# State-space recurrence of a decoder layer: the context's low part in two operations, one unit of eight summed without pairs, and keys' last products ahead of the sums

### What does this kernel compute?

```python
def step(h, inp):                       # over t; B=8 batches, d_inner=1024, 16 states
    dt_t, B_t, C_t, x_t = inp
    dA = jnp.exp(A * dt_t[..., None])
    h = h * dA + (x_t * dt_t)[..., None] * B_t[:, None, :]
    y = jnp.einsum('bdn,bn->bd', h, C_t)
    return (h, y)
...
y = ys.swapaxes(0, 1) + xb * D
out = y * silu(z)
...
kh = (k @ Wk + bk)                      # k = v = ctx_512, 8 x 750 x 256, in the attention
vh = (v @ Wv + bv)
```

### What does the change do?

A unit that is the last of its batch is no longer paired: TensorE sums all its 16 items, four in each part. The context's low part becomes two operations of one half each, one ahead of the new batch's first product with C and one behind it; the counts of its semaphore follow. In even units keys' last products (the third of `keys_values`) come ahead of the third part of the sums instead of behind it.

```diff
-        ITEMS = NS - PAIRS
-        FIRST_OF = (0, 4, 7, 10, 14)
+        FIRST_OF = {True: (0, 4, 7, 10, 14), False: (0, 4, 8, 12, 16)}
...
+        def in_pairs(u):
+            return u % CC != CC - 1
...
             def load_ctx(b):
-                sp.wait_ge(ctx_split, b)
+                sp.wait_ge(ctx_split, CK * b)
...
-            def low_context(b):
-                pool.wait_ge(ctx_high, b + 1)
-                if b >= 1:
-                    pool.wait_ge(v_mm, NC * b)
-                nc.gpsimd.tensor_tensor(cxl[:, :, 0:CTX], cxT, cxh[:, :, 0:CTX].bitcast(F32), ALU.subtract).then_inc(ctx_split, 1)
+            def low_context(b, k):
+                if k == 0:
+                    pool.wait_ge(ctx_high, b + 1)
+                    if b >= 1:
+                        pool.wait_ge(v_mm, NC * b)
+                nc.gpsimd.tensor_tensor(cxl[:, k, 0:CTX], cxT[:, k], cxh[:, k, 0:CTX].bitcast(F32), ALU.subtract).then_inc(ctx_split, 1)
...
                 if u % CC == 0 and b >= 1:
-                    low_context(b)
+                    low_context(b, 0)
...
                     if u == 0 and k == 0:
-                        low_context(0)
-                if u < UNITS - 1:
+                        low_context(0, 0)
+                    if u % CC == 0 and k == 0:
+                        low_context(b, 1)
+                if in_pairs(u):
                     pool.wait_ge(hc_done, NSEG * (u + 1))
...
                 if part == 3:
-                    pe.wait_ge(paired, u + 1)
-                for n in range(FIRST_OF[part], FIRST_OF[part + 1]):
-                    ins = nc.tensor.matmul(yps[:, u % 2, 0:L], ident[:], hc[:, u % 2, :, n], start=(n == 0), stop=(n == ITEMS - 1))
+                    if in_pairs(u):
+                        pe.wait_ge(paired, u // CC * (CC - 1) + u % CC + 1)
+                for n in range(FIRST_OF[in_pairs(u)][part], FIRST_OF[in_pairs(u)][part + 1]):
+                    ins = nc.tensor.matmul(yps[:, u % 2, 0:L], ident[:], hc[:, u % 2, :, n], start=(n == 0), stop=(n == FIRST_OF[in_pairs(u)][4] - 1))
...
                     if u % CC == 0 and third == 2:
-                        pe.wait_ge(ctx_split, b + 1)
+                        pe.wait_ge(ctx_split, CK * (b + 1))
...
                     if k == 0 and u >= 2:
                         sums(u - 2, 3)
+                    if k == 3 and u >= 1 and u % 2 == 0:
+                        keys_values(u, k - 1)
                     if k >= 1 and u >= 1:
                         sums(u - 1, k - 1)
-                    if k >= 1 and u >= 1:
+                    if k >= 1 and u >= 1 and not (k == 3 and u % 2 == 0):
                         keys_values(u, k - 1)
```

More of the change, by code:

```diff
@@ L763, in load_next_stage @@
                     sp.wait_ge(fill_done, NSEG * CC * last)
-                    sp.wait_ge(ctx_split, B)
+                    sp.wait_ge(ctx_split, CK * B)
                     sp.wait_ge(hc_done, NSEG * CC * last)
@@ L899, in high_context @@
                     act.wait_ge(v_mm, NC * b)
-                    act.wait_ge(ctx_split, b)
+                    act.wait_ge(ctx_split, CK * b)
                 nc.scalar.activation(cxh[:, :, 0:CTX], cxT, ACT.Copy).then_inc(ctx_high, 1)
```

### What did one profiled run look like?

One profiled execution on the slowest core, in us unless ns is written; L12 is line 12 of the kernel. 1 busy time (PEld: TensorE's weight loads), 2 busy tenths in 40 slices (PEclk: granted clock), 3 DMA queues, 4 the chain that ended last, 5 costly groups with the idle time before them and its releaser, 6 DMA issues. The chain is left out here.

```text
span 2524.3 us, 39402 instructions
## 1 busy us (share of the span) xinstructions
PE 2371.5 (94%) x14296; PEld 1965.9 (78%) x14296; DVE 1461.9 (58%) x2060; ACT 1232.0 (49%) x2663; POOL 1412.6 (56%) x1023
## 2 busy tenths in 40 slices
PE   6999899999999999879999999898999999999997
PEld 5867578899888986547667766765889999999996
DVE  7904599999999994446666766663532232212322
ACT  4335288878788863325444454442533333323332
POOL 2413389999999993355566566662170170007586
PEclk9999999999999999989999999999999999999999
DMA  4326777667776674465545645631540040002323
GB/s 114 113 65 207 244 239 216 186 199 210 204 206 187 205 212 121 128 154 126 126 112 135 142 118 126 155 94 55 181 151 30 33 163 20 31 17 100 106 78 108
DMA packets 233848, 341.93 MB, mean 135 GB/s; under 512 B 35199, under 2 KB 161799, under 8 KB 232661
## 3 DMA queue, kind: packets, MB, share of 16 engines
q1 hardware_dynamic: 214981, 286.22, 40.3%
q0 software_dynamic: 14624, 50.40, 6.3%
q10 hardware_dynamic: 4080, 3.18, 0.5%
HBM read 212.08 MB, written 127.65 MB: 135 GB/s over the span
## 5 line engine op out<-in xcount | busy, mean ns | idle before, releaser
L994 DVE TENSOR_TENSOR_SCAN s_h<-s_decay,s_ub 128x928 f32<-128x928 f32 x256 | 528.1, 2081 | 10.3 <-PE s_ub L1026 3.0
L1039 PE MATMUL s_yps<-s_hc,identity 128*128 128x224 f32 x1764 | 379.1, 355 | 13.8 <-POOL s_hc L851 13.8
L2268 DVE TENSOR_TENSOR e_hl<-e_ps,e_hh 128x256 fp32r<-128x256 f32 x256 | 108.0, 424 | 485.5 <-ACT e_ps L2345 483.2
L910 ACT ACTIVATE s_decay<-s_dt,s_A 128x224 f32<-128x224 f32 x1024 | 388.1, 472 | 0.0
L1385 DVE TENSOR_REDUCE t_nmax<-t_ps 112x1 fp32r<-112x752 f32 x256 | 240.3, 939 | 232.2 <-PE t_ps L1711 232.0
L2344 ACT ACTIVATE e_hh<-e_ps,e_b 128x256 fp32r<-128x256 f32 x256 | 121.8, 476 | 483.8 <-PE e_ps L2381 483.3
L1342 POOL TENSOR_TENSOR t_part<-t_pT 125x672 f32<-125x672 f32 x128 | 206.8, 1616 | 260.6 <-ACT t_pT L1616 257.9
L1039 PEld LDWEIGHTS s_yps<-s_hc,identity 128*128 128x128 f32 x1764 | 316.3, 191 | 16.1 <-POOL s_hc L851 15.3
L1616 ACT ACTIVATE t_pT<-t_ps 125x448 f32<-125x448 f32 x384 | 180.9, 545 | 253.3 <-PE t_ps L1737 253.1
L851 POOL TENSOR_TENSOR s_hc<-s_h,carry 128x896 f32<-128x896 f32 x128 | 247.3, 1944 | 29.6 <-DVE s_h L994 20.6
L851 POOL TENSOR_TENSOR s_hc<-s_h,s_Cc 128x896 f32<-128x896 f32 x128 | 247.0, 1944 | 22.3 <-DVE s_h L994 20.0
(11 more groups left out here) (266 smaller groups left out, 5178.6 us busy)
## 6 DMA issues: line engine op xcount, KB each, us to landing
s_ut<-ut_d SPq DMA_DIRECT2D x192, 128.0 KB, 3.3
carry<-in_L_ffn_We POOLq DMA_DIRECT2D x24, 1024.0 KB, 5.8
t_k<-kh_d SPq DMA_DIRECT2D x64, 375.0 KB, 6.4
xs_d<-s_zero SPq DMA_DIRECT2D x30, 512.0 KB, 3.6
ut_d<-a_x SPq DMA_DIRECT2D x31, 448.0 KB, 5.5
kh_d<-s_kh SPq DMA_DIRECT2D x32, 375.0 KB, 2.9
kl_d<-s_kl SPq DMA_DIRECT2D x32, 375.0 KB, 3.0
v_d<-s_v SPq DMA_DIRECT2D x48, 250.0 KB
```

The costliest lines, as they stand in the source:

```text
L910: ins = nc.scalar.activation(decay[:, u % 2, :, n, 2:SLOT], dts[:, u % 2].rearrange("p (s t) -> p s t", s=NSEG), ACT.Exp, scale=A[:, u % C ...
L994: nc.vector.tensor_tensor_scan(h[:, k].rearrange("p n t -> p (n t)"), decay[:, u % 2, k].rearrange("p n t -> p (n t)"), ub[:, s % 2, AT:AT ...
L1039: ins = nc.tensor.matmul(yps[:, u % 2, 0:L], ident[:], hc[:, u % 2, :, n], start=(n == 0), stop=(n == ITEMS - 1))
```

### How long did it take before?

| what | value |
|---|---|
| median of three runs | 2529.48 us (2523.59 to 2535.98) |
| profiled execution, its own time | 2525.96 us |
| its span | 2524.3 us |
| busy in the span: PE, DVE, ACT, POOL | 2371.5, 1461.9, 1232.0, 1412.6 us |
| first and last start of products with C (the recurrence's stage) | 328.7 and 967.6 us |
| scans (L994) | 256, 528.1 us busy, 2081 ns each |
| TensorE's sums (L1039) | 1764 records, 379.1 us busy |

### What was predicted before the run?

VectorE was taken to bound the recurrence (busy 78.88 of 81 us); 3 us from fills at seven boundaries and some 2 us from keys made 5 us less, 2525 us, with 2517 to 2533 us in 8 of 10 cases.

### Faster or slower?

Change in run time: -0.36%.

| what | before | after |
|---|---|---|
| median, 15 runs each | 2528.89 us | 2516.71 us |
| lowest and highest | 2520.59 to 2535.98 us | 2512.03 to 2530.07 us |
| ratio after / before | | 0.9964, 95% interval 0.9948 to 0.9981 |
| profiled execution, its own time | 2525.96 us | 2524.33 us |
| its span | 2524.3 us | 2522.7 us |

The kernel became faster by 0.36%, about 9 us: the means of the 15 runs are 2528.1 and 2519.1 us, while the medians are 12.2 us apart. The two profiled executions differ by only 1.6 us, since the one of after was a long one of its fifteen: its attention stage, which the change does not touch, took 814.0 us and that of before 804.4 (from the last scan's start to the experts' first product). What the change did has to be read inside the recurrence.

A forecast was written before the change was run, and what follows sets the result against it.

The forecast's parts named there:

- VectorE's idle time as the ceiling: Recurrence stage: the change can give back only VectorE's waits, 7.1 us for fills and 3.1 for keys, 10.2 us in all.
- seven boundaries at about 0.4 us of fills: Batches' first units: GpSimd about 0.8 us earlier, TensorE's 1.76 us wait about 1 us, fills' gain 3 us in all.
- Keys' order gives some 2 us: Keys' last products ahead of sums of about 1.7 us: high part ready earlier, most of VectorE's 3.1 us wait goes.
- One more fixed part for the low part in two, 0.36 us: GpSimd at a batch's first unit: cutting the context's low part in two costs one operation's fixed part, about 0.36 us.
- The added products fill up the wait: TensorE's two more products in the sums, 0.8 to 0.9 us, fall ahead of its wait for GpSimd; nothing of them shows.
- The rival: After a boundary TensorE, at 96%, sets the pace; added products cost seven times 0.85 us, 2535 us; no separate chance given.

### Why the time fell by more than forecast

**What was forecast.** 5 us less, from a better ending of GpSimd's work at each batch's first unit (3 us) and from keys ready earlier by their own new order (2 us), with 2517 to 2533 us as the range. Measured: a median of 2516.71 us, 0.3 us under the range's lower end, and by the ratio of 0.9964 (interval 0.9948 to 0.9981) 9 us less. The way was forecast rightly, but nearly half of the gain in the recurrence came through the clock, which the forecast did not have.

**The main cause.** It is the pairs left out. At a batch's first unit GpSimd was late by its 1.14 us of pairs on top of 3.14 us of low part, and TensorE, which has hardly any slack in this stage, stood still for 1.8 us, seven times. With the last unit's pairs left out, and nothing else, the recurrence went from 640.7 to 630.0 us and every batch to 78.6 us, as with the whole change (630.7 and 630.0 us in two traces). Timed, this part alone gained about 4.6 us (ratio 0.9982, interval 0.9964 to 1.0), which agrees with the whole change within the noise and does not prove them equal. Two things go together in it, GpSimd's 1.14 us and TensorE's two more products, which take up part of the wait; no run parts them.

**VectorE's idle time as the ceiling: about held.** VectorE's waits for fills and for keys were 10.2 us before. Its scans waited for fills in a further row, which the forecast left out:

```profile
DVE s_h L994 <- PE s_ub L1026: 0.8, 3, 0.3
```

After, the waits for fills were gone, and one keys' wait of 1.6 us in the first units was left. The batches became 11.1 us shorter, a little more than the ceiling, and the stage 10.0 us, as its first units took 1.0 us longer. The forecast took half of this ceiling, and nearly all of it came.

**The step that failed: "seven boundaries at about 0.4 us of fills".** The boundaries, each the passage to a batch's first unit, were taken as alike, with the usual late fill of 0.4 us. That is what an undisturbed one cost: the first batch, whose row holds only a boundary's fills, became 0.44 us shorter. But ten waits of 7.1 us with a longest of 1.5 us already said that they were not alike. With the keys' wait two units later a boundary cost some 0.87 us, and three of the seven cost 2.5 us. Behind these TensorE's granted clock read 0.56 to 0.68 in the 3 us after the 1.8 us wait, the first sums took up to 3.06 us instead of 1.78, and VectorE stood for up to 1.5 us. With the wait filled by products whose result is not used, and GpSimd no earlier, the clock stayed at 1.00, no batch was long, and the stage took 636.3 us, 4.4 less than before. So of the 11.1 us by which the batches became shorter, about 7 x 0.44 = 3.1 us are fills (forecast 3), 7 x 0.43 = 3.0 us keys' waits (forecast 2), and about 3 x 1.65 = 5.0 us the clock (forecast nothing). The Trainium skill ("TensorE: Matmul & The Clock Gate", section "HAM oscillation — how this bites in real kernels") describes waits that send TensorE back to its lower clock, so that the next work starts slowly. The traces agree in kind, behind three, four, three and five of seven waits in the four traces that had them; but the waits in that section's kernel are of about 3 to 5 us, and here 1.7 to 1.9 us were enough.

**"Keys' order gives some 2 us": the size about held, the attribution not.** The change of order alone removed 0.43 us a batch, 3.0 us of the stage (637.7 us). But with the pairs left out alone, in the old order, these waits went as well: they were a late effect of the same lag, two units behind the boundary. In the whole change the order has nothing left to win in the recurrence.

**"One more fixed part for the low part in two, 0.36 us": too high.** Alone, the halves made TensorE's waits 1.89 to 1.93 instead of 1.76 to 1.81 us, and the stage took 645.5 us. Beside the pairs left out they show neither gain nor loss: 630.7 and 630.0 us with them, 630.0 without.

**"The added products fill up the wait": held.** Two more products in each of seven units keep TensorE busy for about 0.9 us a unit (eight records take 1.78 us), and no wait of VectorE came from it. The rival, that TensorE would pay for them in full and end at 2535 us, did not come: with the wait shortened to 0.25 us they stand where TensorE was idle.

**What stays open.** The attention behind took 797 to 817 us from trace to trace; its mean granted clock was 0.96 in the three shortest and 0.94 to 0.95 in the five others. Whether it gives back a part when the recurrence ends without falls, the runs do not settle. On average it was 11 us longer in the four traces without falls, and every timed gain is smaller than that of the recurrence in the traces: 9 us against 10 to 13 for the whole change, 4.6 against 11 to 13 with the pairs left out alone, 1.8 against 4 to 7 with the wait filled. But one trace with falls had 812.7 us as well, and the timed intervals are wide (5 to 13 us for the whole change).

### What carries over to other kernels?

Where two engines are both nearly full, look at the one place in a period where a third is late, and count the whole tail of that wait: late fills, waits two units further on, and the clock behind it. When the same wait costs 0.4 us in some periods and 1.5 us in others, look at the granted clock in the few us behind it before taking an average. Of a change in several parts, try each alone: here one part did all that the stage gained, and another alone gave nothing.

### What did the runs show of the hardware?

A standstill of TensorE of only 1.7 to 1.9 us, between stretches in which it was nearly always busy, lowered its granted clock to 0.55 to 0.72 in the mean of the 3 us from its next product on, in three to five of the seven cases of each of four traces; the eight records behind it took up to 3.1 us instead of 1.78. Which of the seven it was changed between two executions of the same program. With 1.7 us of products put into that gap and only 0.24 us of waiting left, seven of seven boundaries stayed at 1.00.
